# Low rows of B and C by TensorE and ScalarE, residual by ScalarE, paired bx lines, new issue orders, and a tail cut by chunk

## The chip, the cores and the metric

One Trainium2 chip, 8 cores, one launch. Each core computes its part without talking to the others: four cores share one of the two batch entries, and each of the four writes a quarter of its tokens. The time is that of the slowest core, in microseconds on the device; the kernel before takes 733.38 us (median of three runs, 732.62 to 733.99).

## The reference

```python
x = x + mamba(layernorm(x))          # x: (2, 1024, 128)
x = x + ffn(layernorm(x))            # 8 experts, top 2, hidden 512
x = x + attention(layernorm(x))      # random features, 16 heads, m = 32
x = x + ffn(layernorm(x))

# mamba: 4 layers of
h = rms(x, norm_w); xi, z = split(h @ W_in.T)
xc = silu(conv_b + sum(shifted xi * conv_w))          # 4 taps
delta, B, C = split(xc @ W_x.T); delta = softplus(delta @ W_dt.T + b_dt)
h_n[t] = exp(delta * A_n) * h_n[t-1] + delta * xc * B_n[t]     # 16 states n, 256 channels
y = sum_n h_n * C_n + D * xc
x = x + (y * silu(z)) @ W_out.T
# attention: features cos and sin of k @ rf.T, scaled by exp(-|k|^2 / 2) / sqrt(m)
```

## The kernel before

Activations lie transposed: 128 features on partitions, tokens along the free axis. A core works on all 1024 tokens of its batch entry through the state-space layers and the first expert layer, and on its own 256 tokens from the queries on. The 1024 tokens are two chunks of 512, so four layers make eight chunks kk = 0 to 7; a chunk holds 2 halves of 128 channels and 16 states, and g = 16 kk + n numbers the states of all chunks.

One state takes: two decays on ScalarE (`decay`, L1309, exp into one of three PSUM banks), one bx product of 128x1024 on GpSimd (`spread_u`, L1544, u times the row of B that a DMA has spread over the partitions), two scans on VectorE (L1430), one product with C, on VectorE with a C row that TensorE spreads into one PSUM bank (`spread_c` L1207, `product` L1441) for eleven states, on GpSimd (L1555) for the five of POOL_N, and the sum over states on TensorE (`accumulate`, L1194, times the identity). Rings bound how far an engine runs ahead: bx 5, h 6.

The next chunk's projections are cut into pieces and set between the states by four tables written out by hand, PE_ORDER, ACT_ORDER, DVE_ORDER and POOL_ORDER, one tuple per state n. An engine runs its queue in that order, and an instruction that waits holds what is behind it. At a turn of chunks: the gate (L1408, VectorE) multiplies the finished sum with silu(z), `out_proj` (L1171, TensorE) projects it, the residual addition (L1414, VectorE) adds it to x, then come `sq` (ScalarE), `ms` (TensorE), `rstd` (VectorE, the helper at L199: times 1 plus epsilon), `root` (GpSimd), `spread` (TensorE) and `hn` (VectorE), conv, xc, `bc` (projection to B, C and the low-rank dt), `parts` (ScalarE: dt rows L1265, raw rows L1269, rounded rows `hi` L1270), `low` (GpSimd, L1516: raw minus hi, the low rows of B and C), `dt` (TensorE, L1163), `softplus` (ScalarE, from L1274), `kept`, `lost` (GpSimd), `floor`, `log1p`, `delta`, z. In the prologue the same pieces run in a row for chunk 0.

In the last chunk the pieces of the next chunk fall away; EARLY_PE, EARLY_ACT, EARLY_DVE and EARLY_POOL set the normalization and routing of chunk 0 for the expert layer into it. After it `ffn_tensor` runs 16 steps (expert, chunk); VectorE's `drain` adds each to x (L655, L661). Then the third layer norm (`ln_tensor` and others, both chunks together: variances L185, root L199 and L205, spread L192, scale L272), and attention (`att_tensor`, `att_scalar`, `att_vector`): keys, own queries, angles, norms, values, then twelve units of sines, sums and fillers (`busy`, L382), the division (L924) and the output; then layer norm and experts for the own tokens.

## Time and profile before

| | |
|---|---|
| median of three runs | 733.38 us (732.62 to 733.99) |
| profiled execution | 732.11 us |
| its span, slowest core | 730.3 us (cores 722.7 to 730.3) |
| TensorE busy | 638.0 us, 87% |
| VectorE busy | 607.3 us, 83% |
| GpSimd busy | 569.8 us, 78% |
| ScalarE busy | 435.8 us, 60% |
| mean granted clock of TensorE, the core shown | 0.931 |

Busy time is summed over the span, whose stages have different limits; which engine bounds a stage is read from a stretch of its own. Starts are counted in us from the span's first instruction. "Idle before" is how long the engine stood ahead of an instruction, and the arrow names what ended that. A granted clock of 1 is 2.4 GHz, of 0.5 it is 1.2 GHz. VectorE, GpSimd and ScalarE rows are measured; the ends of matmuls are modelled.

### The profile page before, as it was taken

The numbers are of one execution on the slowest core, as the hardware profiler recorded it, in microseconds if no ns is written. First come the engines' busy times: TensorE is split into PE (matmuls) and PEld (weight loads), VectorE is DVE, ScalarE is ACT, GpSimd is POOL, SyncE is SP. The second block draws the span as 40 slices with busy tenths as digits, with TensorE's granted clock in tenths as the row PEclk, the third lists the DMA queues.
The fourth block names the chain that finished last, engine by engine and source line by source line (L and its number), as shares of the span: only waits on it lengthen the run. The fifth ranks groups of instructions, "written<-read, shape, count | busy, mean of one in ns | idle before, by whom it ended". The sixth has DMA issues, their size and how long they took to land. (4 is left out here: it accounts for less than half of the span.)

```text
span 730.3 us, 6790 instructions; the slowest of 8 cores (722.7 to 730.3 us)
## 1 busy us (share of the span) xinstructions
PE 638.0 (87%) x1990; PEld 333.8 (46%) x1990; DVE 607.3 (83%) x662; ACT 435.8 (60%) x698; POOL 569.8 (78%) x274
## 2 busy tenths in 40 slices
PE   7748998997998988999789799864889999989998
PEld 4313334333333433433333333321357777758877
DVE  2279998999999999999999999997866778658546
ACT  1364864684585485577459458434346777719586
POOL 1268999998999999899999999937838898812156
PEclk7977997999999899999999999996999999989999
DMA  6043325223426231431522243321011010000000
GB/s 168 22 145 87 116 62 176 67 86 97 127 85 166 86 104 43 138 102 57 192 72 90 74 150 78 114 58 57 0 58 58 3 56 0 2 31 1 1 1 9
DMA packets 30409, 55.50 MB, mean 76 GB/s; under 512 B 4748, under 2 KB 6156, under 8 KB 30372
## 3 DMA queue, kind: packets, MB, share of 16 engines
q1 hardware_dynamic: 29508, 53.80, 24.4%
q10 hardware_dynamic: 864, 1.26, 0.7%
q8 instruction: 16, 0.26, 0.1%
q14 instruction: 21, 0.17, 0.1%
HBM read 54.39 MB, written 0.66 MB: 75 GB/s over the span
## 5 line engine op out<-in xcount | busy, mean ns | idle before, releaser
L1544 POOL TENSOR_TENSOR m_bx<-m_u,m_bb 128x1024 f32<-128x1024 f32 x128 | 299.4, 2361 | 12.6 <-DVE m_u L1402 8.9
L1309 ACT ACTIVATE m_a_ps<-m_delta,m_aneg 128x512 f32<-128x512 f32 x256 | 172.2, 683 | 137.8 <-DVE m_h L1430 137.4
L1194 PE MATMUL m_y_ps<-m_pd,ident 128*128 128x512 f32 x352 | 177.4, 636 | 0.0
L1430 DVE TENSOR_TENSOR_SCAN m_h<-m_a_ps,m_carry,m_bx 128x512 f32<-128x512 f32 x128 | 157.0, 1268 | 6.1 <-POOL m_bx L1544 4.5
L1430 DVE TENSOR_TENSOR_SCAN m_h<-m_a_ps,m_bx 128x512 f32<-128x512 f32 x128 | 149.3, 1208 | 0.7
L544 POOL TENSOR_TENSOR f_gl<-f_g,f_gh 128x1024 fp32r<-128x1024 f32 (+1 forms) x48 | 103.5, 2171 | 29.9 <-ACT f_gh L522 29.4
L1441 DVE TENSOR_TENSOR m_pd<-m_h,m_c_ps 128x1024 f32<-128x1024 f32 x88 | 107.3, 1220 | 9.7 <-issue 5.1
L1194 PEld LDWEIGHTS m_y_ps<-m_pd,ident 128*128 128x128 f32 x352 | 68.4, 203 | 82.2 <-issue 81.0
L1555 POOL TENSOR_TENSOR m_pq<-m_h,m_cc 128x1024 f32<-128x1024 f32 x40 | 94.3, 2357 | 13.4 <-DVE m_h L1430 13.0
L1194 PE MATMUL m_y_ps<-m_pq,ident 128*128 128x512 f32 x160 | 81.3, 633 | 7.5 <-POOL m_pq L1555 7.5
L1207 PE MATMUL m_c_ps<-m_bc,m_bc_sel 64*128 64x512 f32 x88 | 45.2, 514 | 38.6 <-DVE m_pd L1441 38.6
L517 ACT ACTIVATE f_g<-f_h_ps,f_bias 128x512 f32<-128x512 f32 (+1 forms) x96 | 54.2, 610 | 36.2 <-PE f_h_ps L410 24.4
L1207 PEld LDWEIGHTS m_c_ps<-m_bc,m_bc_sel 64*128 64x128 f32 x88 | 16.6, 189 | 104.0 <-DVE m_pd L1441 70.2
L1141 PE MATMUL banks<-m_hn,m_weff 128*128 128x512 f32 x128 | 59.0, 604 | 1.0 <-DVE m_hn L1374 0.8
L1194 PEld LDWEIGHTS m_y_ps<-m_pq,ident 128*128 128x128 f32 x160 | 31.1, 203 | 46.0 <-issue 38.0
L522 ACT ACTIVATE f_gh<-f_g 128x1024 fp32r<-128x1024 f32 (+1 forms) x48 | 44.1, 919 | 1.5
L655 DVE SCALAR_TENSOR_TENSOR f_part<-f_y_ps,f_bias,f_wb 128x512 f32<-128x512 f32 (+1 forms) x24 | 15.9, 662 | 27.6 <-PE f_y_ps L438 17.6
L205 POOL TENSOR_TENSOR ln_y<-ln_e,minus_half 128x8 f32<-128x8 f32 (+2 forms) x5 | 6.7, 1343 | 38.1 <-DVE ln_e L199 38.1
L434 PE MATMUL f_y_ps<-f_gh,f_wl 128*128 128x512 f32 (+1 forms) x96 | 36.3, 389 | 0.0
L1141 PEld LDWEIGHTS banks<-m_hn,m_weff 128*128 128x128 f32 x128 | 23.0, 189 | 28.2 <-issue 26.2
L408 PE MATMUL f_h_ps<-f_xh,f_wh 128*128 128x512 f32 (+1 forms) x96 | 35.2, 367 | 0.5 <-ACT f_g L517 0.4
L431 PE MATMUL f_y_ps<-f_gh,f_wh 128*128 128x512 f32 (+1 forms) x96 | 34.6, 368 | 0.0
(223 smaller groups left out, 942.0 us busy)
## 6 DMA issues: line engine op xcount, KB each, us to landing
m_bb<-rows SPq DMA_DIRECT2D x128, 256.0 KB, 3.6
m_cc<-rows SPq DMA_DIRECT2D x40, 256.0 KB, 4.8
f_w<-in_ew SPq DMA_DIRECT2D x8, 512.0 KB, 3.3
m_cw<-in_cw SPq DMA_DIRECT2D x3, 512.0 KB, 7.9
m_wp<-in_wp SPq DMA_DIRECT2D x3, 386.5 KB, 7.6
a_w<-in_aw SPq DMA_DIRECT2D x1, 538.0 KB, 3.1
x<-in_x SPq DMA_DIRECT2D x2, 256.0 KB, 7.2
m_cw<-in_cw ACTq DMA_DIRECT2D x1, 512.0 KB, 8.9
```

What stands on the lines that cost most here:

```text
L434: pe.matmul(y_ps, f.wl[ex][:, rows[b]], gh[:, b, :], start=False, stop=False)
L517: act.activation(f.g[:, g % 2, b, 0:e.width], f.h_ps[b][:, 0:e.width], ACT.Gelu_apprx_tanh, bias=f.bias[:, ex * BIAS + b:ex * BIAS + b + 1 ...
L522: act.activation(f.gh[:, g % 2, b - 1:b + 1, 0:e.width], f.g[:, g % 2, b - 1:b + 1, 0:e.width], ACT.Copy).then_inc(s.gh, 1)
L544: pool.tensor_tensor(f.gl[:, g % 2, b, 0:e.width], f.g[:, g % 2, b, 0:e.width], f.gh[:, g % 2, b, 0:e.width].bitcast(F32), ALU.subtract).t ...
L1141: mm = pe.matmul(bank[h], m.weff[:, tap, h * P:(h + 1) * P], m.hn[:, c * T + tap:c * T + tap + T], start=(tap == 0), stop=(tap == TAPS - 1))
L1194: mm = pe.matmul(y_ps[:, h, :], k.ident[:], p[:, h, :], start=False, stop=(at == STATES), skip_group_check=True)
L1207: pe.matmul(c_ps[:, i % C_BANKS, :], m.bc_sel[:, STATES + n:STATES + n + 1].broadcast_to([BC_ROWS, P]), m.bc[:, kk % CHUNKS, :], start=Tru ...
L1309: act.activation(a_ps[:, i % A_BANKS, :], m.delta[:, kk % CHUNKS, h, :], ACT.Exp, scale=m.aneg[:, h * STATES + n:h * STATES + n + 1]).then ...
L1430: dve.tensor_tensor_scan(m.h[:, g % H_RING, h, :], a_ps[:, (HALVES * g + h) % A_BANKS, :], m.bx[:, g % BX_RING, h, :], 0.0 if first else m ...
L1441: dve.tensor_tensor(m.pd[:, i % PD_RING], m.h[:, g % H_RING], cb, ALU.mult).then_inc(s.pd, 1)
L1544: pool.tensor_tensor(m.bx[:, g % BX_RING], m.u[:, kk % CHUNKS], bb, ALU.mult).then_inc(s.bx, 1)
L1555: pool.tensor_tensor(m.pq[:, i % PP_RING], m.h[:, g % H_RING], cb, ALU.mult).then_inc(s.pp, 1)
```

## The change

GpSimd's subtraction for the low rows is dropped. A 64x64 matrix of minus the identity is made once, TensorE adds minus hi onto the raw rows in PSUM (`low`), and ScalarE copies the result to `m.bc` (`bc`). The second half of `dt`, which reuses that bank, waits for this copy.

The residual addition leaves VectorE (but for the last chunk's): ScalarE lays x into the bank (`lay`), the output projection accumulates onto it, and ScalarE copies the sum back to x (`residual`). The mean square plus epsilon is a biased copy on ScalarE (`rstd`).

bx of states (2,3), (4,5) and (8,9) are made by one GpSimd instruction each over 128x2048; a scan waits for the group that holds its state. The rings of B rows and bx grow to 6. GpSimd multiplies with C for states 1, 5, 9, 10 and 12 (before: 1, 5, 7, 9 and 12). The four tables are written anew, and c spreads, carries and products are counted off in turn, so that they may lag behind the state that the table's line names; the EARLY tables stay.

In the tail the third layer norm runs by chunk: the mean of chunk 0 is issued inside the last expert's output, its centre ahead of the last drain, and root, spread and scale are made per chunk. Attention works on chunk 0's keys, angles, norms and values before chunk 1's; own queries come in at unit 2, own norms at unit 5, the own scale after the last unit, and fillers stand in units 0 and 1 too. The attention weights are placed where they overlap nothing of the expert layer and are loaded during it.

```diff
-BB_RING = 5
+BB_RING = 6
-BX_RING = 5
+BX_RING = 6
-POOL_LAG = 3
+C_WRAP = 1
+CARRY_WRAP = 2
+DVE_WRAP = 1
+POOL_WRAP = 1
+U_GROUPS = ((0,), (1,), (2, 3), (4, 5), (6,), (7,), (8, 9), (10,), (11,), (12,), (13,), (14,), (15,))
-POOL_N = (1, 5, 7, 9, 12)
+POOL_N = (1, 5, 9, 10, 12)
 PE_ORDER = (
-    (-2, "c"), (-1, "c", ("out",)), (0,), (("ms",), "c"), (2, 1, "c", ("spread",), 3),
-    ("c", ("conv", 1, 0), ("conv", 1, 1), ("conv", 0, 0)), (4,), ("c", ("conv", 0, 1), 5, ("bc",)), (), ("c",),
-    (("dt",), 6), ("c", 7), ("c", 8, 10), (), (11, 9, "c", ("z",)), (13, "c", 12))
+    (-2,), ("c", -1, "c", ("out",)), (0, ("ms",), "c"), (), (2, ("spread",), 1, "c", ("conv", 1, 0)), (), (),
+    (), (("conv", 1, 1), "c", ("conv", 0, 0), ("conv", 0, 1)), (4, 3), (("bc",), "c", 5, "c"),
+    (("low",), ("dt",), 6), (9, "c", 10, 7), ("c", 8), ("c", 13, ("z",)), (11, "c", 12))
 ACT_ORDER = (
-    ("a0", "a1", "carry"), ("a0", "a1", "carry"), (("skip",), "a0", "a1", "carry"),
-    (("sq",), "a0", "a1", "carry"), ("a0", "a1", "carry"), ("a0", "a1", "carry"), ("a0", "a1", "carry"),
-    ("a0", "a1", ("sg", 1), "carry"), ("a0", "a1", "carry"), ("a0", "a1", ("sg", 0), "carry"),
-    ("a0", "a1", ("parts",), "carry"), ("a0", "a1", "carry", ("softplus",)), ("a0", "a1", "carry"),
-    ("a0", ("kept",), "a1", "carry"), (("log1p",), "a0", "a1", "carry"), ("a0", "a1", "carry", ("zth",)))
+    ("a0", "a1"), ("carry", "a0", "carry", "a1"), (("lay",), "carry", "a0", "a1", ("residual",), ("skip",)),
+    ("a0", "carry", ("sq",), "a1"), ("a0", "carry", ("rstd",), "a1"), ("a0", "carry", "a1"), ("a0", "a1"),
+    ("a0", ("sg", 1), "a1"), ("carry", "a0", "carry", "a1"), ("a0", ("sg", 0), "carry", "carry", "a1"),
+    ("a0", ("parts",), "a1"), ("a0", "carry", ("bc",), "a1"), ("a0", "a1"),
+    (("softplus",), "a0", ("kept",), "carry", "a1"), ("carry", "a0", "a1", "carry"),
+    (("log1p",), "a0", "a1", "carry", ("zth",), "carry"))
 DVE_ORDER = (
-    ("s0", "s1", "p"), (("gate",), "s0", "s1", "p", ("residual",)), ("s0", "s1", "p"),
-    ("s0", "s1", ("rstd",), "p"), ("s0", "s1", "p"), (("hn",), "s0", "s1", "p"), ("s0", "s1", "p"),
...
+    ("p", "s0", "s1", "p", ("gate",)), ("s0", "s1"), ("s0", "s1", "p"), ("s0", "s1"), ("s0", "s1", "p"),
+    (("hn",), "s0", "s1"), ("p", "s0", "s1"), ("s0", ("xc", 1), "s1", "p"), ("s0", "s1", ("xc", 0)),
+    ("s0", "s1", "p"), ("s0", "s1"), ("s0", "p", "s1"), ("s0", "s1"), ("p", "s0", "s1"),
+    (("floor",), "p", ("delta",), "s0", "s1"), ("s0", "p", "s1", ("z",)))
 POOL_ORDER = (
-    ("u", "p"), ("u", "p"), ("u", "p"), ("u", "p"), ("u", "p"), ("u", "p"), ("u", "p", ("root",), ("fold",)),
...
-    (("low",), ("lost",), "u", "p"))
+    ("p",), (), ("u", "u", "u", "u", "p"), (), (("root",), ("fold",), "u", "u", "u"), (), ("p",), ("u",),
+    ("u", "u", "u"), ("p",), (), (), ("p",), (), (), ("u", ("lost",), "u"))
...
@@ mamba_tensor @@
+        elif piece == "low":
+            pe.wait_ge(s.raw, kk + 1)
+            pe.wait_ge(s.hi, kk + 1)
+            pe.wait_ge(s.sel, 2)
+            pe.matmul(bank[1][0:BC_ROWS, :], m.minus[:], m.hi[:], start=False, stop=True,
+                      skip_group_check=True).then_inc(s.low, 1)
         elif piece == "dt":
             pe.wait_ge(s.dtr, kk + 1)
             for i in range(HALVES):
                 if i:
-                    pe.wait_ge(s.hi, kk + 1)
+                    pe.wait_ge(s.bc, kk + 1)
...
@@ out_proj @@
+        wait(pe, s.laid, kk + 1 if kk < LAST else 0)
         for h in range(HALVES):
             mm = pe.matmul(bank[0], m.wo[:, h * P:(h + 1) * P], m.yg[:, h, :],
-                           start=(h == 0), stop=(h == HALVES - 1))
+                           start=(kk == LAST and h == 0), stop=(h == HALVES - 1), skip_group_check=True)
...
@@ mamba_scalar @@
+        elif piece == "rstd":
+            act.wait_ge(s.ms, kk + 1 - CHUNKS)
+            act.activation(m.e4[:], bank[1][:, 0:T // P], ACT.Copy, bias=EPS).then_inc(s.newton, 1)
...
+        elif piece == "bc":
+            act.wait_ge(s.low, kk + 1)
+            wait(act, s.c_ps, len(DVE_N) * (kk - 1))
+            act.activation(m.bc[:, kk % CHUNKS, :], bank[1][0:BC_ROWS, :], ACT.Copy).then_inc(s.bc, 1)
...
+    def lay(kk):
+        act.wait_ge(s.z, min(kk + 2, LAST + 1))
+        if kk < CHUNKS:
+            act.wait_ge(s.x, kk + 1)
+        act.activation(bank[0], x[:, chunk_cols(kk)], ACT.Copy).then_inc(s.laid, 1)
+    def residual(kk):
+        act.wait_ge(s.out_ps, kk + 1)
+        act.activation(x[:, chunk_cols(kk)], bank[0], ACT.Copy).then_inc(s.x, 1)
...
@@ mamba_pool @@
-    def low(kk):
-        pool.wait_ge(s.pad, 3)
-        pool.wait_ge(s.raw, kk + 1)
-        pool.wait_ge(s.hi, kk + 1)
-        pool.tensor_tensor(m.bc[:, kk % CHUNKS, :], m.raw[:], m.hi[:].bitcast(F32), ALU.subtract).then_inc(s.bc, 1)
...
@@ spread_u @@
+        for i in range(g, g + w):
+            pool.wait_ge(s.bb[i % BB_RING], 16 * (i // BB_RING + 1))
+        wait(pool, s.h, HALVES * (g + w - BX_RING))
...
@@ att_tensor @@
+    norm["var"](1)
+    project(0)
     angles(0)
-    pe.wait_ge(own_ready, SHARE)
-    pe.wait_ge(s.qk, 1)
-    pe.matmul(a.ps[0][:, 0:OWN], a.w[:, 0:P], own_xn[:], start=True, stop=True).then_inc(s.qk_ps, 1)
-    for u in range(1, F_SLOTS):
-        angles(u)
-    norms()
-    for c in range(CHUNKS):
-        values(c)
+    norm["spread"](1)
+    angles(1)
+    norms(0)
+    project(1)
+    values(0)
+    angles(2)
+    norms(1)
+    angles(3)
+    values(1)
     for u in range(UNITS):
         if u + F_SLOTS < UNITS:
             angles(u + F_SLOTS)
         (keys if u < TB else queries)(u)
-        if u >= PER_CHUNK:
+        if u == OWN_AT:
+            project_own()
+        if u == OWN_NORMS_AT:
+            own_norms()
+        if u == PER_CHUNK:
+            pe.wait_ge(s.qk, CHUNKS + 1)
+        if u > OWN_AT + 1:
             busy(pe, f, a.ps[0][:], 2 if u < TB else 1)
+        elif u < OWN_AT:
+            pe.wait_ge(s.va, 1)
+            busy(pe, f, a.ps[0][:], 1)
...
@@ att_vector @@
+    squares(0)
+    scale_chunk(1)
+    reduce(0)
+    squares(1)
+    reduce(1)
+    reduce(2)
     scales()
     for c in range(CHUNKS):
         values(c)
+    pick_xn()
...
+    own_scales()
     pick_x()
     divide()
...
@@ build, VectorE's queue @@
             for g in range(AHEAD, all_tokens.last):
+                if g == all_tokens.last - 1:
+                    ln_center(dve, l, ln, 2, 0, x0, xn)
                 drain(dve, all_tokens, e1, f, x0, g)
...
-            for c in range(CHUNKS):
-                ln_center(dve, l, ln, 2, c, x0, xn)
-            ln_root(dve, l, ln, 2)
-            ln_scale(dve, l, ln, 2, xn)
+            chunk_root(dve, l, ln, 2, 0)
+            ln_center(dve, l, ln, 2, 1, x0, xn)
+            ln_scale_chunk(dve, l, ln, 2, 0, xn)
+            chunk_root(dve, l, ln, 2, 1)
```

## Rows read from the trace of the kernel before

**Rows 1.** Windows by stage: stretch, length, busy us per engine, clock, DMA.

```profile
48.09:105.23 57.14, 49.59 (x107) 19.64 (x106) 55.13 (x50) 38.22 (x67) 54.25 (x24) 0.91 0.34 97
105.23:464.34 359.11, 320.39 (x738) 131.95 (x738) 346.85 (x314) 222.44 (x360) 341.16 (x154) 0.95 0.34 103
464.34:530.79 66.45, 46.31 (x103) 19.52 (x104) 57.27 (x53) 25.45 (x38) 46.94 (x22) 0.82 0.20 59
...
642.60:664.70 22.10, 18.93 (x95) 13.90 (x94) 13.43 (x26) 9.47 (x15) 2.97 (x3) 0.85 0.07 26
664.70:692.30 27.60, 27.19 (x189) 23.71 (x190) 18.87 (x38) 21.61 (x43) 5.41 (x10) 1.00 0.00 1
```

**Rows 2.** Lines of VectorE, chunks 1 to 6: busy, mean ns; idle before, releaser.

```profile
L1441 DVE TENSOR_TENSOR m_pd<-m_h,m_c_ps 128x1024 f32<-128x1024 f32 x67 | 81.7, 1219 | 5.7 <-issue 3.5 <-DVE m_h L1430 0.6
...
L1414 DVE TENSOR_TENSOR xn<-xn,banks 128x512 f32<-128x512 f32 x6 | 4.1, 688 | 5.5 <-PE banks L1171 5.4
L199 DVE TENSOR_SCALAR m_e<-banks 128x4 f32<-128x4 f32 x6 | 0.8, 136 | 0.0
```

**Rows 3.** Lines of GpSimd in the same stretch, same columns.

```profile
L1544 POOL TENSOR_TENSOR m_bx<-m_u,m_bb 128x1024 f32<-128x1024 f32 x97 | 226.8, 2359 | 3.6 <-DMA m_bb<-rows 3.1
...
L1516 POOL TENSOR_TENSOR m_bc<-m_raw,m_hi 64x512 fp32r<-64x512 f32 x6 | 7.6, 1274 | 0.0
```

**Rows 4.** VectorE timeline, turn of chunks: start, length, instruction, idle before.

```profile
108.86 1.22 DVE L1408 SCALAR_TENSOR_TENSOR m_ey<-m_y_ps,m_z 128x1024 f32<-128x1024 f32 x1
110.00 2.45 DVE L1430 TENSOR_TENSOR_SCAN m_h<-m_a_ps,m_carry,m_bx 128x512 f32<-128x512 f32 x2
113.52 0.69 DVE L1414 TENSOR_TENSOR xn<-xn,banks 128x512 f32<-128x512 f32 x1 [1.07 <-PE banks L1171]
114.12 2.45 DVE L1430 TENSOR_TENSOR_SCAN m_h<-m_a_ps,m_carry,m_bx 128x512 f32<-128x512 f32 x2
```

**Rows 5.** Timeline of all engines in the last chunk.

```profile
496.67 1.02 POOL L205 TENSOR_TENSOR ln_y<-ln_e,minus_half 128x4 f32<-128x4 f32 x1 [15.26 <-DVE ln_e L199]
...
500.04 2.46 DVE L1430 TENSOR_TENSOR_SCAN m_h<-m_a_ps,m_carry,m_bx 128x512 f32<-128x512 f32 x2 [3.44 <-POOL m_bx L1544]
```

**Rows 6.** Timeline of all engines from the experts' end to attention's first unit.

```profile
642.64 0.69 DVE L661 TENSOR_TENSOR x<-x,f_part 128x512 f32<-128x512 f32 x1
...
649.15 3.78 PE L192 MATMUL ln_ps<-ident,ln_y 128*128 128x128 f32 x16 [1.98 <-POOL ln_y L205]
...
661.47 1.28 ACT L852 ACT_TABLE_LOAD   x1
...
662.76 0.63 ACT L852 ACTIVATE a_sn<-a_r 128x512 f32<-128x512 f32 x1
```

**Rows 7.** Timeline of all engines at attention's end.

```profile
684.80 1.52 DVE L1944 SCALAR_TENSOR_TENSOR own_x<-x,mine,own_x 128x256 f32<-128x256 f32 x3
...
685.77 0.51 ACT L856 ACTIVATE a_cs<-a_ab,const 128x256 f32<-128x256 f32 x1
...
689.05 0.46 DVE L924 TENSOR_TENSOR a_on<-a_o_ps,a_sc 128x288 f32<-128x288 f32 x1 [2.72 <-PE a_o_ps L800]
```

**Rows 8.** Timeline of all engines in the prologue.

```profile
32.39 0.59 ACT L1270 ACTIVATE m_hi<-banks 32x512 fp32r<-32x512 f32 x1
...
34.19 1.02 ACT L1274 ACTIVATE m_sg<-banks 128x1024 f32<-128x1024 f32 x1 [1.22 <-PE banks L1163]
```

**Rows 9.** Timeline of TensorE at the same turn as rows 4.

```profile
110.23 3.18 PE L1171 MATMUL banks<-m_ey,m_wo 128*128 128x512 f32 x4 [0.73 <-DVE m_ey L1408]
...
118.60 3.78 PE L1194 MATMUL m_y_ps<-m_pd,ident 128*128 128x512 f32 x4
...
126.54 1.88 PE L1194 MATMUL m_y_ps<-m_pd,ident 128*128 128x512 f32 x4
```

**Rows 10.** Timeline of ScalarE at that turn.

```profile
110.20 1.30 ACT L1321 ACTIVATE m_y_ps<-m_xc,m_dc 128x512 f32<-128x512 f32 x2 [2.96 <-DVE m_ey L1408]
...
119.06 0.69 ACT L1309 ACTIVATE m_a_ps<-m_delta,m_aneg 128x512 f32<-128x512 f32 x1 [1.76 <-DVE m_h L1430]
```

243 lines of the change are left out of this document (148 added, 95 removed), and 3 rows, old and new, of the table DVE_ORDER.

## The prediction

> **What bounds the kernel now.** I read three views in turn: busy time by stage, then the lines of each engine inside the stage that is longest, then the timelines at the places where the busiest engine stops. The stage windows [rows 1] show the state-space part as three stretches: chunk 0 (57.14 us), chunks 1 to 6 (359.11 us, 59.85 each) and the last chunk to the first expert's weights (66.45 us); together 482.7 of the 730.3 us. VectorE is busy for 55.13, 346.85 and 57.27 of them, GpSimd for 54.25, 341.16 and 46.94. TensorE looks almost as busy, but its work is a sum over states that may lag; nobody waits long for it except at named places. So VectorE sets the pace of chunks 1 to 6, GpSimd follows 1.7% behind it, and the idle time of VectorE (2.0, 12.3 and 9.2 us) together with what can be taken off it is all that can be won there.
>
> The lines of VectorE in chunks 1 to 6 [rows 2] say what the 12.3 us are: 5.5 before the residual addition (L1414), which waits for the output projection, and 5.7 before products (L1441). The timeline at a turn of chunks [rows 4] shows the first: the gate ends at 110.0, VectorE scans one state, and stands 1.07 us until the projection lands; then it spends 0.60 us (113.52 to 114.12) on the addition itself. The last chunk [rows 5] shows another stop: GpSimd sits 15.26 us behind the wait for the early normalization's root, although it has bx products left to make, and when it resumes VectorE has run dry and waits 3.44 us for bx.
>
> After the experts, the path is serial: last addition, mean, centre, square, variance, root, spread, scale, keys, angles, sines. From the end of the last addition at 643.33 to the first sine at 662.76 are 19.4 us [rows 6], with the clock at 0.85 on average; from there TensorE is busy 27.19 of 27.60 us [rows 1].
>
> **The change, part by part.** *Chunks 1 to 6.* From VectorE go six residual additions at 0.60 us (3.6) and six root inputs (0.8, rows 2), so its work falls from 346.85 to 342.4, or 57.1 per chunk. GpSimd loses the low rows, 7.6 us [rows 3], and falls to 333.5, or 55.6 per chunk. Three of sixteen bx lines per chunk become pairs. No row shows a product of 2048 elements, so its cost is bounded from two sides: twice the single line is 4.72 us, and the line plus the slope between it and the 64x512 subtraction is 2.36 + 2 x (2.36 - 1.27) = 4.54. I take 4.6, nearest to both; 18 pairs then save about 2 us, and all of that is off the path, since GpSimd stays 1.5 us a chunk faster than VectorE. A scan now waits for a whole pair; GpSimd starts the pair while VectorE still has the previous two states and the gate to do, so the lead covers it.
>
> ScalarE gets four pieces per chunk: laying x into the bank, the copy back, the copy of the low and high rows, the biased copy of four columns. Each is priced by the decay of 128x512 at 0.69 us [rows 10], about 2.2 us a chunk beside some 37 busy of 60 (222.44 over six, rows 1): no load problem. What counts is order, because a waiting ScalarE holds up the decays that VectorE scans next. The new order after the gate is: decay, residual copy (waits for the projection), two skip lines, decay of state 3. With the projection priced as the four like matmuls of a sum at the full level (1.88, rows 9), the decay is ready 1.9 + 0.7 + 1.3 + 0.7 = 4.6 us after the gate [rows 9, 10]. VectorE by then scans states 1 and 2 (2.45 each, rows 4) and makes one product (1.22, rows 2): it asks for state 3 after 6.1. Slack 1.5 us. With the projection at the lower level (3.78 for the like four) it is short by 0.4. Behind it stand the square, the mean squares, the epsilon, GpSimd's root, the spread and hn: hn is asked for some 12 us after the gate and the chain needs about 10, again with about 2 to spare.
>
> TensorE gets one matmul for the low rows between the parts and the dt projection, and the second half of dt now waits for the copy behind it. In the steady chunks softplus has the decays of state 12 ahead of it and loses nothing; the floor's slack is about half a microsecond. The c spread of the next product stands ahead of the pieces that wait, in every place where one bank would hold VectorE up; where it follows the bc projection (state 7) I find it level with VectorE's demand.
>
> So the floor is 57.1 a chunk. For the idle time that stays I bound: nothing if all slacks hold, 2.0 a chunk if as much comes back as before. I take 0.6, nearer the lower end, since the two named causes (residual, products behind TensorE's waits) are both gone and the slacks above are thin. Chunks 1 to 6: 6 x 57.7 = 346.2, a gain of 12.9 (bounds 16.7 and 4.4).
>
> *Chunk 0* has no gate and no residual; its 2.0 us of idle shrink by 1.4 (bounds 2.0 and 0).
>
> *Last chunk.* The root's wait on GpSimd now stands after the bx of state 10 instead of state 7, so VectorE has three more states (about 10 us of scans and products) in hand while GpSimd waits. That takes the 3.44 and the shortages that follow from it, and the residual goes to ScalarE. Floor: 57.27 - 0.6 = 56.7 against 66.45, a gain of 9.8. Here TensorE has no projections for the next chunk, its clock stood at 0.82 [rows 1], and at the lower level one sum takes 3.78 [rows 9], longer than a state of VectorE (2.45 + 1.22). I leave 3.3 us of idle for that: gain 6.5 (bounds 9.8 and 2).
>
> *Prologue.* Here the low rows stand on the path. Before, the second half of dt follows the end of the high rows (32.98) at once and softplus starts at 34.19 [rows 8]. Now come a matmul of 64x512 and a copy of 64x512 first; the copy is the row of 0.59, the matmul about a quarter of 1.88 (0.47), with two semaphore steps: cost 1.3 (1.1 to 1.5). The subtraction that GpSimd loses was not on this path.
>
> *Norm and attention by chunk.* The mean of chunk 0 goes between the halves of the last expert's output and the centre of chunk 0 ahead of the last drain. That makes the last addition later by a matmul pair and a subtraction, some 2 us (the like addition is 0.69, rows 6), and takes one root, square and spread of chunk 0 off what follows. The keys, angles and values of chunk 0 then overlap the scale of chunk 1. Following the issue orders, with the clock low as before (a spread of 16 matmuls at 3.78, rows 6), the first sine comes about when it did; with the clock up, some 2.5 us earlier. But eight matmuls (own projection, own norms, two fillers) move into the stretch in which TensorE has nothing free [rows 1]; at up to 0.24 each (3.78 by 16, rows 6) that is 1.5 to 1.9 us there. Sum: zero, bounds -2.5 and +2.
>
> At the end the own scale now waits for an exponential after the last sines. The last cosine ends at 686.28; a table load is 1.28 and the next function starts right behind it [rows 6, 7], so the exponential is done about 687.9, and the pick of x (1.52 and its first part, 0.34) at 690.0. The division used to start at 689.05; with TensorE 1.5 later it would start at 690.5, so the pick is just covered. The Trainium skill (ScalarE: Activation LUTs, section What ACT_TABLE_LOAD costs) speaks against this placing: a switch of table set costs the load and then a drain, about 2.66 us in all. Here the row shows no drain: the load at 661.47 ends at 662.75 and the sine starts at 662.76. By that rule the sum would be 0.9 us worse.
>
> *The sum*, against the profiled execution of 732.11: -12.9 - 1.4 - 6.5 + 1.3 + 0 = -19.5, so 712.6. The experts' stages keep their work. The profiled execution lies 1.3 below the median of 733.38; carried over, the median of the new kernel would be 713.9, and I say 714.
>
> **Rivals.** *The idle time moves instead of going* (nearly all slacks above miss by half a microsecond): chunks 1 to 6 gain 4.4, chunk 0 nothing, the last 3.5, prologue +1.3: 733.4 - 6.6 = 727. For it: ScalarE's new waits stand in front of decays. Against it: decays wait for VectorE today (1.76 in the row of 119.06, rows 10), not the other way.
>
> *Slower: the projection late at every turn.* If the two last sums, a spread and the projection all run at the lower level, the projection lands 1.9 + 1.9 + 0.3 + 1.3 = 5.4 us later, ScalarE stands in the residual copy, and after 1.5 of slack VectorE loses 3.9 at each of seven turns: 27 us, and 714 + 27 = 741. It decides from 2.8 us lost per turn on. For it: the row of the projection is 3.18, so part of it ran at the lower level. Against it: the row 126.54 ran at 1.88, and more sums stand directly ahead of the turn in the new order, so that TensorE idles less there.
>
> *The tail's clock stays up.* At 0.85 over 22.10 us some 6.6 us were at the lower level; without that, 2.5 less: 711.5.
>
> *ScalarE stands after the table load* at attention's end for as long again as the load (1.28, rows 6): the pick ends at 691.3, 0.8 later than is covered: 714.8. Against it: the sine that follows its load at once [rows 6].
>
> **How the numbers follow.** Forecast 0.62 (708 to 721 by its own bounds), clock of the tail 0.10, stand behind the load 0.05, idle time that moves 0.15, late projection 0.08. The range of 706 to 726 leaves out most of the last two, 0.2. A difference under 0.2% can't be told from none. Faster by more than that are all but the late projection and a sliver of the moved idle time: 0.91; within 0.03; slower 0.06.
>
> **What would show it.** Right: VectorE's line of the residual gone from chunks 1 to 6 and its idle time there under 6 us; a period of 57.5 to 58 per chunk; VectorE's wait for bx in the last chunk gone; softplus of chunk 0 about 1.3 later; the first sine 15 to 18 us after the last addition. Wrong: VectorE waiting for decays (ScalarE behind the projection or the low rows), for bx pairs, or for c; or GpSimd as the busiest engine, if pairs cost more than twice a single line.

## The result and the profile after

The changed kernel takes 727.28 us (median of 17 runs, 722.88 to 793.37) against 732.47 for the kernel before on the same chip (17 runs). The ratio is 0.9935 (95% interval 0.9907 to 0.9963): a small gain, where the forecast was 714 with a range of 706 to 726. Some executions of several kernels, these two among them, were lengthened on one die; the ratios leave these out, so where a median and a ratio disagree the ratio counts. The profiled execution took 726.67, its span 724.9 on core 6; the other cores lie between 691.8 (core 7) and 724.4.

The table sets the two shown cores side by side, from starts of instructions in the two traces (core 4 before, core 6 after).

| stretch | before | after | difference | forecast |
|---|---|---|---|---|
| start to first scan | 48.09 | 48.27 | +0.2 | +1.3 |
| chunk 0 | 57.14 | 54.34 | -2.8 | -1.4 |
| chunks 1 to 6 | 359.11 | 339.96 | -19.2 | -12.9 |
| last chunk, to the first expert's weights on VectorE | 66.45 | 55.73 | -10.7 | -6.5 |
| from there to the end of the experts' last addition | 112.5 | 114.8 | +2.3 | next two rows with it: 0 |
| that end to the table load ahead of the first sine | 18.1 | 18.1 | 0.0 | |
| that load to the division | 27.6 | 51.3 | +23.8 | |
| division to the end | 41.3 | 42.3 | +1.0 | 0 |
| span | 730.3 | 724.9 | -5.4 | -19.5 |

So the state-space part gained 32.7 us, more than the 20.8 forecast, and attention's units gave 23.8 back. The windows by stage of the changed kernel, core 6, answer to [rows 1] (same columns: stretch, length, busy us of TensorE, its weight loads, VectorE, ScalarE, GpSimd, then granted clock and DMA).

```profile
48.27:102.61 54.34, 47.39 (x107) 19.07 (x107) 53.91 (x50) 38.53 (x68) 52.45 (x20) 0.94 0.40 119
102.61:442.57 339.96, 309.75 (x745) 129.08 (x744) 335.95 (x301) 230.72 (x384) 330.88 (x130) 0.98 0.37 107
442.57:498.30 55.73, 44.42 (x105) 18.50 (x104) 54.76 (x51) 26.47 (x40) 46.67 (x19) 0.91 0.20 59
613.10:632.50 19.40, 18.48 (x72) 12.12 (x72) 9.26 (x19) 6.62 (x9) 3.72 (x5) 0.74 0.00 1
632.50:682.50 50.00, 48.97 (x194) 43.63 (x195) 20.08 (x41) 25.30 (x48) 5.04 (x10) 0.52 0.00 0
```

The last line is the loss: from the first sine to the division the twelve units took 26.3 us before, at a clock of 1.00, and take 50.0 at 0.52, so (1 - 0.52) x 2 x 50 = 48 us of them are at the lower level, and TensorE is as full as before (48.97). The same view of the same execution on core 7 shows the units as they were meant to run:

```profile
613.00:621.00 8.00, 7.99 (x44) 5.23 (x42) 6.83 (x13) 4.61 (x6) 1.60 (x3) 1.00 0.01 2
621.00:625.00 4.00, 2.87 (x19) 2.53 (x20) 3.86 (x9) 3.92 (x8) 0.35 (x1) 1.00 0.00 0
625.00:650.50 25.50, 25.10 (x179) 22.19 (x178) 16.20 (x34) 21.06 (x42) 4.78 (x9) 1.00 0.00 1
```

VectorE and ScalarE do the same work on both cores: 20.08 and 25.30 us in the last line of core 6, 20.06 and 24.98 in the last two of core 7.

Six of the eight cores went as core 6 did (51.1 to 51.4 us from the load to the division), cores 1 and 7 did not (32.2 and 30.7). Where core 6 falls is seen in TensorE's timeline at the first unit (start, length, instruction, idle before): it waits 1.15 us for VectorE's values, the granted clock falls at 634.9, and from 636.4 on the angles take 1.91 where they took 1.02 ahead of the wait. Cores 1 and 7, which do not fall there, have the same wait of 1.15 us.

```profile
631.36 1.02 PE L769 MATMUL a_f_ps<-a_w,a_kT 128*128 128x512 f32 x2
633.53 1.05 PE L811 MATMUL a_kv_ps<-a_va,a_sn 128*128 128x36 f32 x8 [1.15 <-DVE a_va L955]
634.46 1.54 PE L811 MATMUL a_kv_ps<-a_va,a_cs 128*128 128x36 f32 x8
635.81 0.77 PE L386 MATMUL banks<-f_wh 128*128 128x512 f32 x1
636.38 1.91 PE L769 MATMUL a_f_ps<-a_w,a_kT 128*128 128x512 f32 x2
```

The lines of VectorE in chunks 1 to 6, core 6 (busy, mean ns; idle before), answer to [rows 2]: the residual line and the root's input are gone, and the idle time of all lines is 4.0 us in place of 12.3.

```profile
L1536 DVE TENSOR_TENSOR_SCAN m_h<-m_a_ps,m_bx 128x512 f32<-128x512 f32 x96 | 110.9, 1202 | 0.3 <-ACT m_a_ps L1399 0.3
L1547 DVE TENSOR_TENSOR m_pd<-m_h,m_c_ps 128x1024 f32<-128x1024 f32 x67 | 80.7, 1204 | 1.9 <-DVE m_h L1536 1.5
...
L1480 DVE SCALAR_TENSOR_TENSOR m_hn<-xn,m_wp,banks 128x512 f32<-128x512 f32 x6 | 4.5, 742 | 1.7 <-PE banks L195 1.6
```

Those of GpSimd, with the shapes kept apart, answer to [rows 3]: a pair takes 4.53 us, and the low rows are gone.

```profile
L1647 POOL TENSOR_TENSOR m_bx<-m_u,m_bb 128x1024 f32<-128x1024 f32 x61 | 142.7, 2360 | 0.5
L1647 POOL TENSOR_TENSOR m_bx<-m_u,m_bb 128x2048 f32<-128x2048 f32 x18 | 81.3, 4530 | 0.0
```

The timeline of GpSimd in the last chunk answers to [rows 5]: the stop ahead of the root is 2.27 us in place of 15.26, and VectorE no longer waits for bx.

```profile
470.73 1.02 POOL L208 TENSOR_TENSOR ln_y<-ln_e,minus_half 128x4 f32<-128x4 f32 x1 [2.27 <-DVE ln_e L202]
```

And the prologue, all engines, answers to [rows 8]: from the start of the high rows to softplus 3.05 us, where it was 1.80.

```profile
31.32 0.59 ACT L1355 ACTIVATE m_hi<-banks 32x512 fp32r<-32x512 f32 x1
...
32.00 0.42 PE L1234 MATMUL banks<-m_hi,m_minus 64*64 64x512 f32 x1 [1.96 <-ACT m_raw L1353]
...
32.45 0.59 ACT L1360 ACTIVATE m_bc<-banks 64x512 fp32r<-64x512 f32 x1 [0.55 <-PE banks L1234]
...
34.37 1.02 ACT L1364 ACTIVATE m_sg<-banks 128x1024 f32<-128x1024 f32 x1 [1.32 <-PE banks L1241]
```

### The profile page after: what moved, and what is told of

The parts are those of the page before. It is cut to its first block and busy times, and to the rows that moved or that the text cites. A ratio compares the mean times of both kernels' runs of the same rounds, so it can differ in the third digit from the quotient of the medians.

```text
span 724.9 us, 6781 instructions; the slowest of 8 cores (691.8 to 724.9 us)
## 1 busy us (share of the span) xinstructions
PE 651.8 (90%) x2000; PEld 351.6 (49%) x2000; DVE 593.0 (82%) x651; ACT 446.5 (62%) x728; POOL 556.0 (77%) x243
## 5 line engine op out<-in xcount | busy, mean ns | idle before, releaser
L1647 POOL TENSOR_TENSOR m_bx<-m_u,m_bb 128x1024 f32<-128x1024 f32 (+1 forms) x104 | 295.3, 2865 | 24.5 <-DVE m_u L1508 23.9
L1536 DVE TENSOR_TENSOR_SCAN m_h<-m_a_ps,m_carry,m_bx 128x512 f32<-128x512 f32 x128 | 155.4, 1262 | 0.0
L550 POOL TENSOR_TENSOR f_gl<-f_g,f_gh 128x1024 fp32r<-128x1024 f32 (+1 forms) x48 | 103.7, 2174 | 32.9 <-ACT f_gh L528 32.3
L1273 PEld LDWEIGHTS m_y_ps<-m_pd,ident 128*128 128x128 f32 x352 | 65.9, 196 | 98.1 <-issue 75.9
L1273 PE MATMUL m_y_ps<-m_pq,ident 128*128 128x512 f32 x160 | 79.4, 619 | 2.1 <-POOL m_pq L1657 2.1
L1212 PE MATMUL banks<-m_hn,m_weff 128*128 128x512 f32 x128 | 60.8, 620 | 1.2 <-DVE m_hn L1480 1.2
L1286 PEld LDWEIGHTS m_c_ps<-m_bc,m_bc_sel 64*128 64x128 f32 x88 | 16.4, 186 | 77.3 <-DVE m_pd L1547 50.5
L1273 PEld LDWEIGHTS m_y_ps<-m_pq,ident 128*128 128x128 f32 x160 | 28.1, 191 | 32.3 <-issue 28.5
L922 POOL TENSOR_SCALAR a_r<-a_r 128x512 f32<-128x512 f32 (+1 forms) x12 | 6.7, 562 | 46.6 <-DVE a_r L938 46.6
```

The source lines that it names most:

```text
L550: pool.tensor_tensor(f.gl[:, g % 2, b, 0:e.width], f.g[:, g % 2, b, 0:e.width], f.gh[:, g % 2, b, 0:e.width].bitcast(F32), ALU.subtract).t ...
L1212: mm = pe.matmul(bank[h], m.weff[:, tap, h * P:(h + 1) * P], m.hn[:, c * T + tap:c * T + tap + T], start=(tap == 0), stop=(tap == TAPS - 1))
L1273: mm = pe.matmul(y_ps[:, h, :], k.ident[:], p[:, h, :], start=False, stop=(at == STATES), skip_group_check=True)
L1286: pe.matmul(c_ps[:, i % C_BANKS, :], m.bc_sel[:, STATES + n:STATES + n + 1].broadcast_to([BC_ROWS, P]), m.bc[:, kk % CHUNKS, :], start=Tru ...
L1536: dve.tensor_tensor_scan(m.h[:, g % H_RING, h, :], a_ps[:, (HALVES * g + h) % A_BANKS, :], m.bx[:, g % BX_RING, h, :], 0.0 if first else m ...
L1647: pool.tensor_tensor(m.bx[:, slot:slot + w], u, bb, ALU.mult).then_inc(s.bx, 1)
```

## The experiments

Two questions. First, why the units ran at the lower level: theory CLOCK (the new tail lets the clock fall ahead of the units, which cannot raise it), against WORK (the new order is longer by itself) and ARRIVAL (the faster state-space part brings the fall with any tail). Second, why the state-space part gained more than its floor allowed, and which part of the change pays. Lengths of stretches at the lower level (51.2, 10.2 and others) are read from the granted clock in the traces.

### Which half carries the loss

e1 keeps the new state-space part and takes the tail of the kernel before (norm, attention functions, placing and load of the weights):

```diff
-            ln_variance(pe, l, k, ln, 2, 0)
-            second_mean(1)
-            ln_spread(pe, l, k, ln, 2, 0)
+            for c in range(CHUNKS):
+                pe.wait_ge(e1.acc, all_tokens.last - CHUNKS + c + 1)
+                ln_mean(pe, l, k, ln, 2, c, x0)
+            ln_tensor(pe, l, k, ln, 2)
...
-            for c in range(CHUNKS):
-                chunk_power(pool, l, k, ln, 2, c)
+            ln_power(pool, l, k, ln, 2)
```

> The changed state-space part (pairs of bx, low rows on TensorE and ScalarE, residual and epsilon on ScalarE, new orders) with the tail of the kernel before (norm of both chunks together, own projection and own norms ahead of the units). Theory CLOCK (the new tail leaves TensorE thinly used ahead of the first unit, its clock falls to the lower level there and the units cannot raise it, some 23 us): the first sine to the division takes 27.6 to 28.6 us again, the state-space part keeps its gain of about 30, time about 702. Theory WORK (the new order of the units is longer by itself, whatever the clock): also about 702. Theory ARRIVAL (the faster state-space part brings the low clock to the units with any tail): first sine to division about 51, time about 725.

Measured: 704.93 us, ratio 0.9649 (0.9585 to 0.9713). Load to division takes 27.6 to 28.6 on all cores. Units of the slowest core, window:

```profile
632.00:660.40 28.40, 28.34 (x202) 25.25 (x201) 20.42 (x40) 24.39 (x46) 5.71 (x11) 0.97 0.00 1
```

ARRIVAL falls: the faster part alone does not bring the low clock.

e2 is the mirror: the state-space part of the kernel before with the changed tail.

```diff
+            ffn_tensor(..., lambda: second_mean(0))
+            ln_variance(pe, l, k, ln, 2, 0)
+            second_mean(1)
+            ln_spread(pe, l, k, ln, 2, 0)
...
```

> The state-space part of the kernel before with the changed tail (norm and attention by chunk). CLOCK: the units stand at the lower level as in the changed kernel, first sine to division about 51 on most cores, time 732.5 + 23 = about 755, at most 2.5 less by the norm. WORK: also about 755, and as long on a core whose clock stays up. ARRIVAL: 732, first sine to division 28 to 31.

Measured: 758.11 us, ratio 1.0398 (1.0343 to 1.0453). Four cores take 51.0 to 51.1 us from load to division, the slowest core's window:

```profile
662.10:713.30 51.20, 50.05 (x200) 43.88 (x199) 21.37 (x45) 26.59 (x50) 5.38 (x10) 0.54 0.00 1
```

Three others fell 14 us behind the first unit, for 27.3 to 30.7 us, and take 41.3 to 41.5. Core 0, which fell later still and for 10.2 us only, takes 32.7. So by the ratios the tail alone makes the kernel slower by some 29 us, the state-space part alone makes it faster by some 26, and the change as a whole (5 faster) shows a small rest, though the two parts do not add up to it exactly. That core 0 is short speaks against WORK.

### What lets the clock fall

e3 puts six fillers into TensorE's wait ahead of the first unit:

```diff
         if u == 0:
+            busy(pe, f, a.kv_ps[:], 6)
             pe.wait_ge(s.ones, 1)
```

> The changed kernel, with six matmuls of 128x512 whose result nobody reads in the wait of TensorE just ahead of the first unit (some 2.8 us at the lower level, 1.3 at the upper one, the wait itself was 1.15). CLOCK: if this wait is what lets the clock fall, the units run at the upper level on most cores, first sine to division about 31, time about 705. WORK: nothing moves, 727 to 729. ARRIVAL has no opinion on this one beyond 727.

Measured: 710.32 us, ratio 0.9712 (0.9649 to 0.9776). Timeline of TensorE at the first unit, slowest core, where the wait was:

```profile
637.24 1.95 PE L386 MATMUL a_kv_ps<-f_wh 128*128 128x512 f32 x6
639.03 0.98 PE L812 MATMUL a_kv_ps<-a_va,a_sn 128*128 128x36 f32 x8
```

Load to division is 30.6 to 32.3 on all eight cores, and none falls at the first unit. WORK falls as the cause of the 23 us: the same units in the same order run in 31 to 32 with six matmuls more.

e4 puts 13 fillers into the waits of the norm instead, and none ahead of the unit:

```diff
             ln_variance(pe, l, k, ln, 2, 0)
+            busy(pe, f, a.kv_ps[:], 2)
             second_mean(1)
+            busy(pe, f, a.kv_ps[:], 3)
             ln_spread(pe, l, k, ln, 2, 0)
+            busy(pe, f, a.kv_ps[:], 2)
...
     norm["var"](1)
+    busy(pe, f, a.kv_ps[:], 3)
     project(0)
+    busy(pe, f, a.kv_ps[:], 3)
     angles(0)
```

> The changed kernel, with 13 such matmuls in the waits of TensorE between the last addition of the experts and the first angles (2 after the variance of chunk 0, 3 after the mean of chunk 1, 2 after the spread of chunk 0, 3 before and 3 after the projection of chunk 0), none ahead of the first unit. CLOCK: the low stretch of 10.2 us that starts at the last addition goes on most cores (some 2 to 4 us); if the fall ahead of the units comes from the thin use in this stretch, the units stay up as well and the time is about 702, if it comes from the wait ahead of the first unit alone, they fall and the time is about 724. WORK: 724 to 727 with first sine to division at 51.

Measured: 726.51 us, ratio 0.9949 (0.9910 to 0.9988). Windows of core 7, from last addition to load and from there to the division:

```profile
615.80:630.90 15.10, 15.10 (x81) 10.86 (x81) 8.04 (x16) 5.35 (x9) 3.36 (x4) 1.00 0.00 1
630.90:682.10 51.20, 50.05 (x199) 43.88 (x198) 21.32 (x45) 26.56 (x49) 5.38 (x10) 0.54 0.00 0
```

The norm runs at 1.00 on six cores and is 3.0 us shorter there, and on five of these the units fall all the same, right at the first unit and for 51.2 us. On the other three cores the clock fell 14 to 25 us behind the first unit, for 10.2 to 34.1. So a low clock in the norm is not needed for the fall.

e10 has both sets of fillers (13 and five):

```diff
+            busy(pe, f, a.kv_ps[:], 5)        # ahead of unit 0, beside e4's 13
```

> The changed kernel with the 13 fillers of the norm and five more ahead of the first unit. CLOCK: the units run at the upper level on all cores, first sine to division at most 32, last addition to first sine about 15 (18 without the fillers of the norm): 705 to 708. WORK (beyond the clock the new order of the units costs some 3 us against the old one, by own projection, own norms and the wait for VectorE's values): not under 704. If the clock still falls on some cores: 725.

Measured: 706.69 us, ratio 0.9655 (0.9621 to 0.9690). Windows of core 0, same two stretches:

```profile
616.00:631.10 15.10, 15.10 (x82) 10.89 (x81) 8.04 (x15) 5.38 (x9) 3.36 (x4) 1.00 0.00 1
631.10:661.70 30.60, 30.21 (x207) 25.92 (x206) 21.11 (x44) 26.12 (x49) 5.41 (x10) 1.00 0.00 1
```

Three cores still fall for 10.2 us inside the units (32.0 to 32.2), the others not at all. Against e4 only the five fillers ahead of the first unit differ: with them no core falls there. This run also prices the new tail with the clock held: against e1 its norm is 3.2 shorter, its units 3 longer, and from the eighth gate to the end it takes 197.4 (median core) where e1 takes 196.7. It is worth nothing.

e11 lets the clock fall and puts eight fillers more behind unit 1:

```diff
-            busy(pe, f, a.ps[0][:], 1)
+            busy(pe, f, a.ps[0][:], 1 if u == 0 else 9)
```

> The changed kernel with eight more fillers of 128x512 behind unit 1, where the clock has already fallen, and nothing ahead of unit 0. CLOCK, with units that cannot raise it by themselves but a dense run that can: two units and the run at the lower level (about 13 us), the other ten at the upper, first sine to division 38 to 42, time 714 to 719. If such a run does not raise it: 729 to 731 with 54 us. WORK: 727 to 729.

Measured: 720.18 us, ratio 0.9815 (0.9771 to 0.9858). Timeline of TensorE, core 4: the angles ahead of the run take 1.91, those behind it 1.20, and from there on the units run as on core 7 above.

```profile
637.35 1.91 PE L769 MATMUL a_f_ps<-a_w,a_kT 128*128 128x512 f32 x2
...
642.32 4.19 PE L386 MATMUL banks<-f_wh 128*128 128x512 f32 x9
646.31 1.20 PE L769 MATMUL a_f_ps<-a_w,a_kT 128*128 128x512 f32 x2
```

Six cores take 37.3 to 37.4 from load to division. A dense run raises the clock that ten units did not raise in the changed kernel. Two cores (3 and 7) had not fallen at the first unit and fell later, for 30.7 us; they set the time. So the run helps where it stands, and the units behind it can still fall.

e12 is e1 with 15 fillers in the norm:

```diff
             for c in range(CHUNKS):
+                busy(pe, f, a.kv_ps[:], 3 * c)
                 pe.wait_ge(e1.acc, all_tokens.last - CHUNKS + c + 1)
...
                 ln_variance(pe, l, k, ln, 2, c)
+                busy(pe, f, a.kv_ps[:], 2 + 6 * c)
...
+            busy(pe, f, a.kv_ps[:], 2)
```

> The changed state-space part, the tail of the kernel before, and 15 fillers in TensorE's waits between the last addition and the projection of keys (3 ahead of the mean of chunk 1, 2 and 8 behind the variances, 2 behind the spreads). If the low stretch of 6.8 us there is what the rival of the forecast priced at 2.5: last addition to first sine 15.7 in place of 18.2, time about 702.5. If the fillers stand in the way or the clock falls all the same: 705 to 707.

Measured: 713.33 us, ratio 0.9708 (0.9641 to 0.9775), by the median slower than e1 (704.93), though the intervals overlap and the profiled execution took 705.13. The norm took 16.4 on three cores, without any low clock in it, and 17.7 on the others (e1: 18.3), but the three fell inside the old units, as core 1's window from load to division shows:

```profile
622.20:661.20 39.00, 38.95 (x202) 35.19 (x202) 20.40 (x39) 24.62 (x47) 5.74 (x11) 0.68 0.00 1
```

So the wait is not the only way in: the old units, whose first four have no filler, can fall too. That left open whether these thin units or the wait decide, which the last two runs ask.

e13 is e12 with one filler in each of the first four units:

```diff
-        if u >= PER_CHUNK:
-            busy(pe, f, a.ps[0][:], 2 if u < TB else 1)
+        if u < TB:
+            busy(pe, f, a.ps[0][:], 1 if u < PER_CHUNK else 2)
+        else:
+            busy(pe, f, a.ps[0][:], 1)
```

> The run before with the old tail and the filled norm (713.3; three of eight cores fell to the lower level for 27.3 us from the fifth unit on), with one filler more in each of the first four units, which had none. Theory THIN (units without a filler use TensorE so thinly that the clock can fall in them, whatever stands ahead): no core falls in the units, first sine to division 28.5 on all (27.6 and four fillers at 0.21), last addition to first sine 16.4 to 17.6, time 702 to 704. Rival AHEAD (the fall is decided by what stands ahead of the first unit): three cores fall as before, 712 to 714.

Measured: 716.23 us (six runs, 703.19 to 770.81), ratio 0.9639 (0.9596 to 0.9681); the profiled execution took 703.19. Windows of the slowest core, norm and units:

```profile
615.20:631.60 16.40, 16.19 (x85) 11.32 (x85) 9.83 (x19) 6.26 (x10) 2.62 (x3) 1.00 0.11 35
631.60:660.10 28.50, 28.44 (x206) 25.21 (x206) 20.41 (x39) 24.41 (x47) 5.75 (x11) 1.00 0.00 1
```

All eight cores take 28.5 in the units. THIN holds for the old tail. This version has the lowest ratio of all, though its interval and those of e1 and e10 overlap.

e14 puts two fillers more into the first four units of the changed kernel, and none ahead of the first:

```diff
+        if u < PER_CHUNK:
+            busy(pe, f, a.o_ps[:], 2)
         if u == OWN_AT:
```

> The changed kernel with two fillers more in each of the first four units and nothing added ahead of the first. AHEAD (the wait of TensorE ahead of the first unit lets the clock fall): it falls there on about six cores as in the changed kernel, and the denser units raise it again after some 10 us: first sine to division 37 to 42, time 714 to 719. THIN (the units themselves are the trigger): the clock stays up on most cores, 32.5 from first sine to division, 706 to 709. If the units cannot raise it even so: 729 to 732.

Measured: 711.83 us, ratio 0.9736 (0.9696 to 0.9777). Windows of core 0, first unit and the rest:

```profile
633.10:637.00 3.90, 2.75 (x19) 1.95 (x17) 3.76 (x9) 3.86 (x6) 0.61 (x1) 0.98 0.00 0
637.00:667.00 30.00, 29.67 (x193) 25.65 (x194) 17.49 (x37) 22.39 (x44) 4.77 (x9) 0.95 0.00 1
```

Seven of eight cores fall at the first unit as AHEAD says, but six of them for 3.4 us and one for 10.2 in place of 51.2, less than the 10 expected; load to division is 33.9 on the six. So in the new tail the fall comes at the first unit, and the few fillers in the first units are why it lasted. Core 7, with the same wait, did not fall at all.

The starts of the first unit and the granted clock of every core put the runs of the new tail together. Where TensorE waited 1.15 us ahead of the first unit, the clock fell within 2 us of it on 28 of 38 cores (the changed kernel, e2, e4, e11, e14); where fillers stood in the wait, on none of 16 (e3, e10). So the wait makes the fall likely there, not certain. What else decides on a core was not found, nor whether the fillers help by closing the wait or by being dense work.

### What pays in the state-space part

e6, e7 and e8 undo one part each on e1. The windows run from the first gate to the seventh (six chunks) on a core of each run with the shortest such stretch, or one within 0.1 us of it; e1 first, a core at a clock of 1.00.

```profile
105.50:443.20 337.70, 304.90 (x744) 126.63 (x744) 335.67 (x301) 231.44 (x384) 330.77 (x130) 1.00 0.36 107
```

e6, the residual on VectorE again:

```diff
-(("lay",), "carry", "a0", "a1", ("residual",), ("skip",))      # ACT_ORDER, state 2
+("carry", "a0", "a1", ("skip",))
-("s0", "s1", "p")                                              # DVE_ORDER, state 2
+("s0", ("residual",), "s1", "p")
```

> Base here and in the next two: the changed state-space part with the tail of the kernel before (704.9). Undone: the residual goes back to VectorE as an addition of 128x512 between the two scans of state 2, and ScalarE neither lays x into the bank nor copies it back. Theory VECTOR (VectorE alone gives the pace of the new kernel): 0.6 a chunk for seven chunks, plus what it waits for the projection, 709 to 713. Rival SCALAR (ScalarE's two further pieces cost as much in late decays): 704 to 706.

Measured: 706.68 us, ratio 0.9685 (0.9645 to 0.9724).

```profile
105.50:446.90 341.40, 305.81 (x744) 126.56 (x744) 339.36 (x308) 226.41 (x372) 330.72 (x130) 1.00 0.45 106
```

3.7 us in six chunks, 0.62 each, and VectorE's busy time grew by the same 3.7. The kernel's time lies between the two theories (709 to 713 and 704 to 706); the wait for the projection that VECTOR allowed for did not come, as VectorE's idle time stayed at 2.0. VECTOR holds in the stretch.

e7, the low rows on GpSimd again:

```diff
-(("low",), ("dt",), 6)                   # PE_ORDER
+(("dt",), 6)
-("a0", "carry", ("bc",), "a1")           # ACT_ORDER
+("a0", "carry", "a1")
-("p",), (), (), ("u", ("lost",), "u"))   # POOL_ORDER, states 12 to 15
+("p",), (("low",),), (), ("u", ("lost",), "u"))
```

> Undone on the same base: the low rows of B and C go back to a subtraction of 64x512 on GpSimd (1.27 us a chunk), without the matmul and the copy. Theory VECTOR (GpSimd has time to spare): 703 to 705.5, the prologue 1.3 shorter. Rival POOL (GpSimd, busy for some 331 of 340 us in chunks 1 to 6, has none): up to 1.27 a chunk less that prologue, 708 to 713.

Measured: 711.74 us, ratio 0.9711 (0.9651 to 0.9770).

```profile
99.20:445.20 346.00, 309.67 (x738) 129.52 (x738) 336.45 (x301) 228.12 (x378) 338.00 (x136) 0.98 0.35 104
```

8.3 us in six chunks, 1.4 each. GpSimd's busy time grew by 7.2 and now passes VectorE's, whose idle time went from 2.0 to 9.6, with 3.7 of it in three waits for GpSimd's products. POOL holds: the low rows had to go. Whether the place given to them in GpSimd's order has a share in the 8.3 was not tested.

e8, every bx in a line of its own:

```diff
-U_GROUPS = ((0,), (1,), (2, 3), (4, 5), (6,), (7,), (8, 9), (10,), ...
+U_GROUPS = tuple((n,) for n in range(STATES))
...                                       # POOL_ORDER: three "u" more
```

> Undone on the same base: every bx in a line of its own, sixteen of 2.36 us a chunk in place of ten and three pairs of 4.53. Theory VECTOR: 0.57 a chunk on GpSimd, hidden, 704 to 706. Rival POOL: 0.57 a chunk on the path, 708 to 710.

Measured: 709.92 us, ratio 0.9710 (0.9663 to 0.9756).

```profile
102.40:440.20 337.80, 304.99 (x744) 126.65 (x744) 335.75 (x301) 231.52 (x384) 333.26 (x148) 1.00 0.38 107
```

GpSimd has 2.5 us more, the stretch the same length (337.80 against 337.70): the pairs are hidden. The kernel's own time lies 5 us above e1's, in the range that POOL expected (708 to 710), with overlapping intervals; but from first scan to eighth gate the median core takes 452.3 (e1: 453.6). On the slowest cores of the two profiled executions, 3.9 us apart, 2.6 lie in chunks 1 to 6 (347.2 at a clock of 0.96 against 344.6 at 0.97) and 1.0 ahead of the first scan.

e5 asks about the spacing of VectorE's instructions, from the other side: the kernel before, with each product one scan later.

```diff
                 if item == "s0":
                     scan(g, 0)
+                    if n and n - 1 in DVE_N:
+                        product(g - 1)
...
-                elif item == "p":
+                elif item == "p" and n == STATES - 1:
                     product(g)
```

> The kernel before with one thing changed: VectorE makes the product of a state one scan later (behind the first scan of the next state), so that it no longer follows the scan whose result it reads; and the wait for the own scan at states whose product GpSimd makes is gone. All else is as before. Theory DRAIN (an instruction of VectorE that reads what the one just ahead of it wrote starts some 0.12 us later than one that does not: 1.292 against 1.175 from scan to product in the two traces): 8 such places a chunk and 20 scans a chunk that start 0.025 earlier, 1.0 to 1.9 a chunk, time 719 to 725. Rival POOL (GpSimd, at 56.9 of 59.85 a chunk, and the waits for the projection give the pace; VectorE just waits longer elsewhere): 731 to 733.

Measured: 782.20 us, ratio 1.0729 (1.0666 to 1.0793): neither theory. From scan to product the median of the starts fell from 1.29 to 1.16, as DRAIN says, but the orders of the other engines still fit the old place, and the waits of VectorE (window 112 to 510, core 7: us in all, times, longest) ate it:

```profile
DVE m_hn L1374 <- PE banks L192: 18.9, 6, 4.3
DVE xn L1414 <- PE banks L1171: 16.0, 6, 3.5
DVE m_xc L1379 <- ACT m_sg L1258: 9.9, 6, 1.9
DVE m_ey L1408 <- PE m_y_ps L1194: 8.8, 6, 1.5
```

Here a step moved by one scan cost 50 us, with the four tables left as they were. The spacing had to be tested without moving anything.

e9 does that: e1, where a product also waits for the last scan issued, which it does not read.

```diff
-        dve.wait_ge(s.h, HALVES * (g + 1))
+        dve.wait_ge(s.h, issued[0])
```

> Base: the changed state-space part with the tail of the kernel before (704.9; 56.28 a chunk on a core whose clock is not disturbed). One change, no order moved: each product of VectorE also waits for the end of the last scan that VectorE itself issued, though it does not read it. Theory DRAIN (following what the engine has just written costs some 0.12 us, as read from the stage before): 9 of 11 products a chunk get it, 1.0 a chunk, 57.3 a chunk, some 8 us in all, 711 to 714, and from scan to product 1.29 in place of 1.175. Rival ORDER (the shorter spacing has another cause): 56.3 a chunk and 704 to 706.

Measured: 712.04 us, ratio 0.9714 (0.9679 to 0.9749). The shortest six chunks take 346.60 (57.8 each, other cores 57.9 to 59.0). Timeline of VectorE at one place, e1 on core 0 and then e9 on core 1:

```profile
164.40 4.56 DVE L1483 TENSOR_TENSOR_SCAN m_h<-m_a_ps,m_bx 128x512 f32<-128x512 f32 x4
168.87 1.19 DVE L1494 TENSOR_TENSOR m_pd<-m_h,m_c_ps 128x1024 f32<-128x1024 f32 x1
```

```profile
169.47 4.56 DVE L1486 TENSOR_TENSOR_SCAN m_h<-m_a_ps,m_bx 128x512 f32<-128x512 f32 x4
174.07 1.22 DVE L1497 TENSOR_TENSOR m_pd<-m_h,m_c_ps 128x1024 f32<-128x1024 f32 x1
```

The product comes 4.47 us after the first of four scans in e1, 4.60 in e9, and the median from scan to product goes from 1.175 to 1.29. DRAIN holds, and the run costs 1.5 a chunk. On the core with the shortest stretch 0.9 of it is the spacing of starts (1.0 was expected), the rest mostly two single waits of 1.8 and 1.4 us; VectorE's idle time there is 6.9 us in place of 2.0.

## Why the prediction was wrong, point by point

**The step that failed** is "Norm and attention by chunk", its sum of "zero, bounds -2.5 and +2". It measured +26.1 on the shown cores (2.3 + 0.0 + 23.8). It counted matmuls moved into the units and left their rate as it was, since [rows 1] had 1.00 there. That rate was no property of the units: e3, e10 and e14 show that it hangs on what stands ahead of them and on the fillers in them. The new order made a wait ahead of the first unit, TensorE fell there on six of eight cores, and the units stayed low for 51.2 us. The 2.3 was foreseen (some 2 us for a later last addition); the time that the norm was to give back for it did not come on those six: the low clock in the norm lasted 10.2 us in place of 6.8. On cores 1 and 7 it lasted 3.4, and 2.4 us came. With the clock held (e10) the step was right: 197.4 from the eighth gate to the end against 196.7. The rival "tail's clock stays up" looked at the right quantity and only at the norm, and only upwards; no rival had the clock fall in the units.

**The floor of 57.1 a chunk** was mis-sized. It was VectorE's busy time less what was removed, 342.4 for six chunks; measured 335.95. The 6.5 between them is spacing: the 48 products placed right behind a scan in chunks 1 to 6 before read that scan's result and started 1.29 after it by the median; now most read an older one and start 1.175 after it. e9, which puts that wait on every product, loses 5.6 us again in the spacing of starts. The empty wait for the own scan at GpSimd's states is gone too; its share was not separated. The idle time kept, 0.6 a chunk, was right (4.0 in six). So chunks 1 to 6 gained 19.2, beyond the upper bound of 16.7.

**Chunk 0** gained 2.8 (1.4 forecast, bound 2.0): 1.6 of idle time, and 1.2 of VectorE's busy time (55.13 to 53.91), which the forecast had held as it was. **The last chunk** gained 10.7 (6.5 forecast, bound 9.8): the stop of GpSimd went as described, VectorE's busy time fell to 54.76 where the floor had 56.7, and of the 3.3 of idle set aside for the low clock 1.0 came (55.73 - 54.76, at a clock of 0.91 in place of 0.82). That the busy time in these two stretches fell by the same spacing is likely, not shown.

**Off the path** was right for the pairs (e8) and their price (4.53 against 4.6), wrong for the low rows: once VectorE needs 56 a chunk, GpSimd with the low rows is the bound (e7, 1.4 a chunk). **ScalarE's order** held: VectorE waited 0.3 us for decays in six chunks. **The prologue** cost 1.25 (1.3 forecast); start to first scan grew by 0.2 only because the earlier part of that execution was shorter (the high rows start at 31.32 in place of 32.39).

**The end of attention.** On core 7, ScalarE's timeline has the exponential 0.02 us behind the end of its table load, so the rival that stands there is out.

```profile
647.04 1.28 ACT L912 ACT_TABLE_LOAD   x1
648.34 0.20 ACT L912 ACTIVATE a_ex<-banks 128x32 f32<-128x32 f32 x1
```

The Trainium skill (ScalarE: Activation LUTs, What ACT_TABLE_LOAD costs) has a drain there and some 2.7 us in all; the row has 1.28, and the measurement decides.

The pick of x, though, is not quite covered there: TensorE's last sum ends at 649.70, and the division starts at 650.49, right behind the pick. So up to 0.8 us of the 3 that the new units take more is this step. On core 6, whose units are low, the division waits for TensorE.

```profile
649.04 1.53 DVE L2055 SCALAR_TENSOR_TENSOR own_x<-x,mine,own_x 128x256 f32<-128x256 f32 x3
650.49 0.45 DVE L977 TENSOR_TENSOR a_on<-a_o_ps,a_sc 128x288 f32<-128x288 f32 x1
```

**The other rivals.** "The idle time moves" had 727, which is what came, for a reason that did not happen: VectorE's idle time went from 12.3 to 4.0. The late projection did not come either. Of the signs for being right, the period (56.7 a chunk in place of 57.5 to 58) and the first sine (19.4 us after the last addition on core 6, 17.1 on core 7, in place of 15 to 18) missed.

**The sum** with measured terms, on the shown cores: +0.2 - 2.8 - 19.2 - 10.7 + 2.3 + 23.8 + 1.0 = -5.4. With core 7's 30.7 from load to division in place of 51.3 it would have been -26.0, so 706, which is near e1's and e10's 705 to 707.

## What to carry to other kernels

Fillers belong to the order that they stand in: whoever moves waits or work in a stretch of small matmuls must look at the granted clock of that stretch on every core, and give the clock falling there a chance and a price of its own. Busy time was no floor for an engine whose instructions follow their own results (VectorE here): set something else between the two, but move the orders of the other engines with it. When a large change moves the time little, run its halves apart before explaining anything: here they were -26 and +29.
